# A decoder layer on one core: eighteen score units in front instead of twenty-two, the first shift ahead of four loads, and five places in another order

## The chip, the core and the metric

The kernel runs on one core of one Trainium2 chip. The core has TensorE (PE in the rows, its weight loads PEld), VectorE (DVE), ScalarE (ACT), GpSimd (POOL) and SyncE (SP). Each engine works through its own list of instructions in the order in which the program wrote them, and waits on semaphores that other engines or transfers raise. The metric is the device time of one execution in microseconds (us); before the change the median of 3 runs is 227.04 us (226.97 to 227.65).

## The reference

One decoder layer over 4 batches of 256 positions with 128 features, in fp32: self-attention of 16 heads of 8 features with relative positions, cross-attention of one head against a context, and a gated network of 512 hidden features. After each of the three the input is added and the sum normalised.

```python
x = _layernorm(x + attn(x, Wq, Wk, Wv, Wo, b_o, rel_k_emb, rel_v_emb))
x = _layernorm(x + xattn(x, ctx, ctx, mask, Wq, bq, Wk, bk, Wv, bv, Wo, bo))
x = _layernorm(x + ffn(x, w1, s1, w2, s2, h1, hs1, h2, hs2, w3, s3))
# attn: H = 16, dk = 8
scores = (Q @ K.T + Q . rel_k[clip(j - i, -32, 32)]) / sqrt(dk)
ctx = softmax(scores) @ V + softmax(scores) . rel_v[clip(j - i, -32, 32)]
# ffn
h = silu(x @ w1.T * s1) * (x @ w2.T * s2)
h = gelu(h @ h1.T * hs1); h = gelu(h @ h2.T * hs2); return h @ w3.T * s3
```

## The kernel before

The 1024 query rows are cut into two tiles of 512 (`f` = 0, 1). The self-attention of a tile is cut into 16 units: one batch `b` and four heads `g` each, so there are 32 units (`UNITS`), and `unit(q)` gives tile, batch and heads of unit `q`.

Each unit is worked twice. First `natural(u)` computes its scores with the queries on the partitions (L608, two pairs of heads into banks 0 and 1) and the scores against the 66 relative positions (L617, bank 2), and VectorE's `maxima(u)` takes the row maxima of both (L1379, L1382). After four units `maxima` makes the shift, the negated row maximum, for two batches and half of the heads (L1389, L1391). The shift then travels: TensorE turns it (`turn_shift`, L588), ScalarE copies it (`copy_shift`, L985), GpSimd cuts it into three bf16 parts (`cut_shift`, L1198 to L1201), and after two such cuts SyncE writes the parts to memory and reads them back as rows of the stacked queries `q_st` (`place_shift`, L445 and L450). GpSimd's `flatten(q)` (L1220) gathers the stacked queries of a unit, and only then `scores(q)` (L629) can compute the scores a second time, transposed and with the shift already inside. VectorE adds the relative part (`add_relative`, L1407 and L1410), ScalarE takes the exponentials (`probabilities`, L994 and L998), GpSimd keeps the border (`keep_border`, L1226), and `values(q)` (L649) multiplies by the values, two units later (`LAG`). After four units ScalarE copies their result (`copy_values`, L1004), TensorE turns it (`turn_values`, L661) and VectorE keeps it (`keep_values`, L1417).

The program is written out by hand for each engine. `AHEAD` = 22 units of `natural` come in front, before the first `scores`. Behind the front units stand further steps (`STEPS_BEHIND`): the relative scores in 20 groups (`relative`, L576, and its copy `copy_relative`, L978; groups 0 to 9 are tile 0's, 10 to 19 tile 1's) and the projections of the cross-attention (`fold`, `kT`, `xv`). `flat`, which `flatten` fills, lies on the context's memory, so the first `flatten` waits for `xv`. From unit 0 on, `scores(q)`, `natural(q + 22)` and `values(q - 2)` take turns until `natural` is through; then `scores` and `values` go on alone.

The banks of PSUM that `scores`, the relative groups and the projections use come in two pairs, which `PAIRS` hands out alternately in program order; `pair_free` lets an item start when the item two places earlier in that list has been read. For a unit that means: its relative part added, and its first exponential taken.

From unit 16 on tile 0's own chain runs beside tile 1's units: the relative values (`relative_values`, L691), the heads (`turn_heads`, L700), `attention_out(0)` (L709), the first normalisation (L1465 to L1489, with GpSimd's `reciprocal_deviation`, L1235), `turn_x` (L720), `cross_q(0)` (L725), `cross_scores(0)` (L733), `mask_scores` (L1503), the softmax of the cross-attention (`cross_exp`, L1036) and `cross_values(0)` (L755). Then come the gates (L773) and the hidden layers (L788), most of the last 75 us. The weights of gates and hidden layers are each split into an upper and a lower part (`copy_gate_weights`, L1067, with GpSimd's `lower_gate_weights`, L1262; `copy_hidden_weights`, L1072, with VectorE's `lower_hidden_weights`, L1516).

SyncE's list is one queue: each of its transfers is issued behind all that were written before it, and a wait in it holds all that stand behind.

## Time and profile before

| | us |
|---|---|
| median of 3 runs | 227.04 (226.97 to 227.65) |
| the profiled execution's own time | 226.39 |
| its span, first to last instruction | 224.6 |
| PE busy | 195.4 (87%) |
| VectorE busy | 156.6 (70%) |
| ScalarE busy | 124.8 (56%) |
| GpSimd busy | 103.5 (46%) |
| mean granted clock of TensorE | 0.960 |

The busy share of an engine is an average over stages with different limits: an engine with a low share may be the one that all others wait for in one stage. A timeline row gives a start, a duration, the engine and line, what is written from what, and in square brackets the idle time ahead of it and what ended that. The chain of waits is followed back from the last instruction, so what stands in it set the end. A matmul's end is modelled, so differences of starts are safer than ends. "Granted clock" is TensorE's clock as a share of 2.4 GHz; 0.5 is the lower level of 1.2 GHz.

### The profile page before, as it was taken

What the parts mean: (1) busy time and instruction counts of PE and PEld (TensorE: products, weight loads), DVE (VectorE), ACT (ScalarE), POOL (GpSimd) and SP (SyncE); (2) the same over time, 40 slices, a digit from 0 to 9 for tenths busy, and PEclk for the clock granted to TensorE, in tenths of its full rate; (3) what the DMA queues carried; (4) which work ended last, traced back from release to release, by engine and by line L of the source; (5) the groups of instructions that cost most, each with busy time, mean ns of one, the idle gap of its engine ahead of it and who ended that gap; (6) DMA issues with size and microseconds to landing.
All of it is one profiled execution on the core that took longest, in us unless ns stands there. A gap on an engine that the chain in (4) does not pass through costs nothing.

```text
span 224.6 us, 4815 instructions
## 1 busy us (share of the span) xinstructions
PE 195.4 (87%) x1882; PEld 143.5 (64%) x1882; DVE 156.6 (70%) x351; ACT 124.8 (56%) x198; POOL 103.5 (46%) x156
## 2 busy tenths in 40 slices
PE   7985599998859797999878868999999999999990
PEld 4643357677737464766655646577877888787890
DVE  6798799999698997653988658679583264672024
ACT  4800048749944545785754796496734955654220
POOL 9207354147959484853798715280673030030003
PEclk9996589999997997999999999999999999999999
DMA  5376999910000000002250006020000000010001
GB/s 162 106 206 182 224 294 283 308 50 11 10 1 12 9 3 3 13 12 75 115 187 3 1 3 187 3 93 3 0 0 0 0 4 0 0 47 0 3 0 47
DMA packets 14438, 14.93 MB, mean 66 GB/s; under 512 B 1872, under 2 KB 11344, under 8 KB 14416
## 3 DMA queue, kind: packets, MB, share of 16 engines
q1 hardware_dynamic: 12928, 12.92, 19.6%
q10 hardware_dynamic: 1488, 1.71, 3.2%
q8 instruction: 15, 0.25, 0.5%
q14 instruction: 7, 0.06, 0.1%
HBM read 12.33 MB, written 2.29 MB: 65 GB/s over the span
## 4 chain that ended last, share of the span: by engine, by line
PE 44%; DVE 20%; ACT 10%; SPq 9%; POOL 9%; DMA 4%; issue 3%; POOLq 0%; DVEq 0%; ACTq 0%
PE ps L788 17%; PE ps L691 5%; DVE mq L1379 5%; PE ps L773 5%; PE ps L649 4%; SPq L382 3%; PE ps L629 3%; DMA m_way<-mt 3%; DVE R L1410 3%; ACT R L978 2%; POOL flat L1220 2%; PE ps L733 2%; PE ps L812 2%; PE ps L755 2%; SPq L417 2%
## 5 line engine op out<-in xcount | busy, mean ns | idle before, releaser
L1379 DVE TENSOR_REDUCE mq<-ps 128x2 f32<-128x512 f32 x64 | 41.0, 682 | 4.5 <-PE ps L608 4.3
L788 PE MATMUL ps<-hid,h_upper 128*128 128x512 f32 x128 | 41.0, 402 | 1.1 <-issue 0.5
L608 PE MATMUL ps<-k_st,q_st 128*128 128x256 bf16 x128 | 24.3, 303 | 8.0 <-DMA k_st<-k_way 4.7
L788 PEld LDWEIGHTS ps<-hid,h_upper 128*128 128x128 f32 x128 | 23.4, 188 | 7.3 <-DVE hid L1540 1.0
L788 PE MATMUL ps<-hid,h_lower 128*128 128x512 f32 x64 | 25.0, 390 | 0.0
L994 ACT ACTIVATE poth<-ps 128x512 f32<-128x512 f32 x32 | 19.0, 593 | 10.6 <-DVE ps L1407 10.4
L1235 POOL TENSOR_SCALAR rstd<-mv 128x2 f32<-128x2 f32 x12 | 3.1, 262 | 45.9 <-DVE mv L1483 45.6
L629 PE MATMUL ps<-flat,k_st 128*128 128x128 bf16 x256 | 20.5, 225 | 2.8 <-ACT poth L994 2.2
L1220 POOL COPY flat<-q_st 128x512 bf16<-128x512 bf16 x32 | 22.1, 694 | 0.0
L1410 DVE TENSOR_TENSOR R<-ps,R 128x512 f32<-128x512 f32 x32 | 21.8, 682 | 0.3
L608 PEld LDWEIGHTS ps<-k_st,q_st 128*128 128x128 bf16 x128 | 11.9, 119 | 15.8 <-DVE mq L1379 8.4
L629 PEld LDWEIGHTS ps<-flat,k_st 128*128 128x128 bf16 x256 | 15.7, 100 | 9.0 <-issue 6.3
L1226 POOL COPY Rx<-poth 128x128 f32<-128x128 f32 x32 | 11.1, 346 | 22.5 <-ACT poth L994 22.0
L998 ACT ACTIVATE R<-R 128x512 f32<-128x512 f32 x32 | 20.2, 631 | 0.5 <-DVE R L1410 0.4
L1407 DVE TENSOR_TENSOR ps<-ps,Rx 128x128 f32<-128x128 f32 x32 | 9.3, 290 | 14.3 <-PE ps L629 14.2
L978 ACT ACTIVATE R<-ps 128x1024 f32<-128x1024 f32 x16 | 15.4, 1030 | 4.5 <-PE ps L576 4.5
L1198 POOL CAST mt<-nmT 16x256 bf16<-16x256 f32 x8 | 6.1, 758 | 21.1 <-ACT nmT L985 13.6
L649 PE MATMUL ps<-R,vw 128*32 128x128 f32 x256 | 14.3, 297 | 1.3 <-ACT pvc L1004 1.3
L985 ACT ACTIVATE nmT<-ps 16x256 f32<-16x256 f32 x8 | 3.0, 370 | 22.5 <-PE ps L588 20.6
L649 PE MATMUL ps<-poth,vw 128*32 128x128 f32 x256 | 13.8, 286 | 0.0
L788 PEld LDWEIGHTS ps<-hid,h_lower 128*128 128x128 f32 x64 | 12.0, 188 | 2.6
L576 PE MATMUL ps<-q_st,table 128*128 128x128 bf16 x160 | 11.9, 218 | 2.0 <-ACT R L978 1.8
(152 smaller groups left out, 419.8 us busy)
## 6 DMA issues: line engine op xcount, KB each, us to landing
h_whole<-in_h SPq DMA_DIRECT2D x2, 1024.0 KB, 5.1
k_st<-k_way SPq DMA_DIRECT2D x12, 128.0 KB, 4.4
q_way<-q_part SPq DMA_DIRECT2D x4, 192.0 KB, 3.9
k_way<-k_part SPq DMA_DIRECT2D x4, 192.0 KB, 2.9
k_st<-k_way ACTq DMA_DIRECT2D x6, 128.0 KB, 4.6
q_st<-q_way SPq DMA_DIRECT2D x6, 128.0 KB, 4.4
slide<-in_relv SPq DMA_DIRECT2D x1, 768.0 KB, 6.8
xT_sb<-in_xT SPq DMA_DIRECT2D x2, 256.0 KB, 3.1
```

Of the source, the lines that this page charges most:

```text
L576: last = mm(ps[:, bank + e // 4, e % 4 * P:(e % 4 + 1) * P], table[:, at:at + P], q_st[:, f, :, :, k, :].rearrange("p h e b -> p e h b"), ...
L608: last = mm(ps[:, n % 2, e * S:(e + 1) * S], positions(f, b, h), keys(b, h), start=True, stop=True)
L629: last = mm(ps[:, at, k * P:(k + 1) * P], keys(b, h)[:, jh * P:(jh + 1) * P], queries(q, k), start=True, stop=True)
L649: last = mm(ps[32 * k:32 * k + 32, 7, q % G * P:(q % G + 1) * P], vw[:, at:at + 32], p, start=(side == 0), stop=(side == 1))
L691: last = mm(ps[32 * g:32 * g + 32, bank + e // 2, e % 2 * 256:e % 2 * 256 + 256], slide[:, u % 2, u // 2 * DK:(u // 2 + 4) * DK], p, start ...
L788: last = mm(ps[:, BANKS[f][o], :], h_part[layer][m][:, c:c + P], hid[f][:, layer, a, k, :], start=(k == 0 and n == 0), stop=(k == NO - 1 a ...
L978: run(to, ps[:, bank:bank + 2, :].rearrange("p n (k e m) -> p m e (n k)", k=4, e=2), ACT.Copy).then_inc(rel_copied, 1)
L994: run(poth[:, q % POTH].rearrange("p k i -> p (k i)"), ps[:, bank_of("unit", q) + 1, :], ACT.Exp, scale=float(DK) ** -0.5).then_inc(exp_ot ...
L998: run(tile, tile, ACT.Exp, scale=float(DK) ** -0.5).then_inc(exp_near, 1)
L1220: gp.tensor_copy(flat[:, q % FLAT], q_st[:, f, K4 * g:K4 * g + K4, :, :, b]).then_inc(flat_done, 1)
L1379: v.tensor_reduce(mq[:, at, h:h + 2], ps[:, n % 2, :].rearrange("p (h j) -> p h j", h=2), AX.X, ALU.max).then_inc(nat_read, 1)
L1410: v.tensor_tensor(tile, ps[:, bank, :].rearrange("p (k i) -> p k i", k=K4), tile, ALU.add).then_inc(near_added, 1)
```

## The change

`AHEAD` falls from 22 to 18. The relative groups 11 to 19 leave the front and stand behind single units instead (`REL_BEHIND`, on TensorE and ScalarE); group 10 is the last step in front. The bank for the second turn of values changes from 2 to 7, since bank 2 is in use for longer, and that turn and its keeping move to unit 10. `EARLY_SHIFTS`, the shifts that turn through bank 7, falls from 5 to 4 with `AHEAD`. SyncE places the first shift ahead of four loads. ScalarE's upper part of the gate weights moves from front unit 18 to unit 10. On GpSimd their lower parts move from the front to units 11 and 12, the slide's centring from unit 2 to unit 8, and the first `flatten` calls ahead of the last early cut. The five places are: `scores(q)` ahead of `attention_out(0)` and of `cross_q(0)`, `relative_values(1, 1)` ahead of the last `turn_values`, the upper part of the first hidden weights on ScalarE one place earlier, and its lower part and `cut_x(0)` on VectorE earlier.

```diff
-AHEAD = 22
+AHEAD = 18
...
     [("kT", 1)],
-    [("rel", 10), ("rel", 11)],
     [("xv", 0)],
     [("xv", 1)],
-    [("rel", 12), ("rel", 13)],
-    [("rel", 14), ("rel", 15)],
-    [("rel", 16), ("rel", 17)],
-    [("rel", 18), ("rel", 19)]]
-REL_BEHIND = {}
+    [("rel", 10)]]
+REL_BEHIND = {0: 11, 1: 12, 3: 13, 4: 14, 5: 15, 7: 16, 8: 17, 9: 18, 11: 19}
-TURN_BANK = (7, 2, 2, 2, 2, 2, 2, 7)
+TURN_BANK = (7, 7, 2, 2, 2, 2, 2, 7)
@@ SyncE
             stack_second_queries()
+            place_shift(0, 0)
             sp.dma_start(g_whole[:, W1:W2], w1).then_inc(ld_gates, 16)
             sp.dma_start(g_whole[:, W2:], w2).then_inc(ld_gates, 16)
             sp.dma_start(slide[:], relv).then_inc(ld_slide, 16)
             sp.dma_start(w3_sb[:], w3.rearrange("(k p) o -> p k o", p=P)).then_inc(ld_w3, 16)
-            for f in range(2):
-                for half in range(2):
-                    place_shift(f, half)
+            place_shift(0, 1)
+            for half in range(2):
+                place_shift(1, half)
@@ TensorE
             for q in range(UNITS):
+                if q == 31:
+                    turn_probabilities(0, 1)
+                scores(q)
                 if q == 25:
                     attention_out(0)
                 if q == 28:
                     cross_q(0)
-                if q == 31:
-                    turn_probabilities(0, 1)
-                scores(q)
                 if q + AHEAD == UNITS:
                     turn_shift(2 * B - 1)
-                if q in (6,):
+                if q in (6, 10):
                     turn_values(q // G - 1)
...
-                if q in (11, 14, 18, 22, 26):
-                    turn_values(1 if q == 11 else q // G - 1)
+                if q in (14, 18, 22, 26):
+                    turn_values(q // G - 1)
...
             values(UNITS - 1)
+            relative_values(1, 1)
             turn_values(2 * B - 1)
-            relative_values(1, 1)
@@ ScalarE
-                if u == 18:
-                    copy_gate_weights()
...
                 if q == 29:
-                    copy_hidden_weights(0, 0)
                     cross_exp(0, 0)
...
+                if q == 10:
+                    copy_gate_weights()
...
+                if q == 28:
+                    copy_hidden_weights(0, 0)
@@ GpSimd
-            for n in range(B):
+            for n in range(EARLY_SHIFTS - 1):
                 cut_shift(n)
-            lower_gate_weights(0)
-            lower_gate_weights(1)
             for q in range(FLAT):
                 flatten(q)
-            for n in range(B, EARLY_SHIFTS):
-                cut_shift(n)
+            cut_shift(EARLY_SHIFTS - 1)
...
-                if q == 2:
+                if q in (11, 12):
+                    lower_gate_weights(q - 11)
+                if q == 8:
                     centre_slide()
@@ VectorE
-                if q in (6, 12):
-                    keep_values(q // G - (1 if q == 6 else 2))
+                if q in (6, 10):
+                    keep_values(q // G - 1)
...
+                if q == 29:
+                    lower_hidden_weights(0, 0)
             keep_values(6)
-            lower_hidden_weights(0, 0)
-            lower_hidden_weights(0, 1)
             moments(1, 0, 0)
             moments(1, 0, 1)
             normed(1, 0, 0)
             normed(1, 0, 1)
+            lower_hidden_weights(0, 1)
+            cut_x(0)
             keep_values(2 * B - 1)
             sum_reciprocal(1)
-            cut_x(0)
```

What this moves on the engines is seen at three places. Most lines of the changed program lie 2 to 4 lower in number than the same lines before. First SyncE behind the second tile's stacked queries (`q_st<-q_way`); `m_way<-mt` and `q_st<-m_way` are a shift's way out and back. Before:

```order
L417 DMA q_st<-q_way 16x16x256 x6
L437 DMA g_whole<-in_w 128x512
L438 DMA g_whole<-in_w 128x512
L439 DMA slide<-in_relv 128x1536
L440 DMA w_sb<-in_w 128x4x128
L445 DMA m_way<-mt 16x3x256 x2
L450 DMA q_st<-m_way 6x8x256 x2
```

SyncE at the same place now:

```order
L413 DMA q_st<-q_way 16x16x256 x6
L437 DMA m_way<-mt 16x3x256 x2
L442 DMA q_st<-m_way 6x8x256 x2
L448 DMA g_whole<-in_w 128x512
L449 DMA g_whole<-in_w 128x512
L450 DMA slide<-in_relv 128x1536
L451 DMA w_sb<-in_w 128x4x128
```

The first shift's four transfers, with their two waits, stand ahead of the gates' weights, the slide and the last weights (`w_sb<-in_w` here).

Next TensorE at the first `scores` (`ps<-flat,k_st`), with `natural` (`k_st,q_st` and `table,q_st` x4) and the relative groups (`q_st,table`, x8 for one group). Before, from the nineteenth front unit's relative groups on:

```order
L576 MATMUL ps<-q_st,table 128x128 x16
L588 MATMUL ps<-con,negm 16x128 x2
L608 MATMUL ps<-k_st,q_st 128x256 x4
L617 MATMUL ps<-table,q_st 128x66 x4
L576 MATMUL ps<-q_st,table 128x128 x16
L629 MATMUL ps<-flat,k_st 128x128 x8
L608 MATMUL ps<-k_st,q_st 128x256 x4
L617 MATMUL ps<-table,q_st 128x66 x4
L629 MATMUL ps<-flat,k_st 128x128 x8
L608 MATMUL ps<-k_st,q_st 128x256 x4
```

TensorE at the first `scores` now, from the second part of `xv` on:

```order
L539 MATMUL ps<-xw_sb,ctx_sb 128x128 x4
L586 MATMUL ps<-con,negm 16x128 x2
L606 MATMUL ps<-k_st,q_st 128x256 x4
L615 MATMUL ps<-table,q_st 128x66 x4
L574 MATMUL ps<-q_st,table 128x128 x8
L627 MATMUL ps<-flat,k_st 128x128 x8
L606 MATMUL ps<-k_st,q_st 128x256 x4
L615 MATMUL ps<-table,q_st 128x66 x4
L574 MATMUL ps<-q_st,table 128x128 x8
L627 MATMUL ps<-flat,k_st 128x128 x8
L606 MATMUL ps<-k_st,q_st 128x256 x4
L615 MATMUL ps<-table,q_st 128x66 x4
```

The first `scores` stands behind front unit 17 instead of 21, and one relative group stands between each of the first units and the next.

Last, TensorE at unit 25: `con,catt` is `turn_heads(0)`, `w_sb,cattT` is `attention_out(0)`, `R,vw` and `poth,vw` are `values`. Before:

```order
L649 MATMUL ps<-poth,vw 32x128 x4
L700 MATMUL ps<-con,catt 128x128 x4
L709 MATMUL ps<-w_sb,cattT 128x128 x4
L629 MATMUL ps<-flat,k_st 128x128 x8
L649 MATMUL ps<-R,vw 32x128 x4
```

TensorE at unit 25 now:

```order
L647 MATMUL ps<-poth,vw 32x128 x4
L698 MATMUL ps<-con,catt 128x128 x4
L627 MATMUL ps<-flat,k_st 128x128 x8
L707 MATMUL ps<-w_sb,cattT 128x128 x4
L647 MATMUL ps<-R,vw 32x128 x4
```

`attention_out(0)` stands behind `scores(25)`; `cross_q(0)` has changed places with `scores(28)` in the same way.

## Rows read from the trace of the kernel before

**Rows 1.** Windows: busy us (instructions) of PE, PEld, DVE, ACT, POOL, clock, DMA.

```profile
51.44:60.59 9.15, 7.24 (x105) 6.28 (x104) 6.78 (x14) 9.13 (x11) 8.20 (x11) 1.00 0.05 13
60.59:87.02 26.43, 20.96 (x299) 14.52 (x296) 25.44 (x57) 13.56 (x25) 17.72 (x33) 0.94 0.02 5
```

**Rows 2.** Chain of waits, 41 to 51 us: start, duration, what.

```profile
41.00 6.44 DMA m_way<-mt
...
50.87 0.38 ACT nmT L985
```

**Rows 3.** Timeline, 39 to 61 us: first cut, last front units, xv, first add.

```profile
39.21 0.77 POOL L1201 TENSOR_TENSOR mt<-nm_rest,mt 16x256 bf16<-16x256 f32 x1
...
48.21 1.28 DVE L1379 TENSOR_REDUCE mq<-ps 128x2 f32<-128x512 f32 x2
...
49.77 1.29 DVE L1379 TENSOR_REDUCE mq<-ps 128x2 f32<-128x512 f32 x2
...
50.05 1.13 PE L541 MATMUL ps<-xw_sb,ctx_sb 128*128 128x128 f32 x8
...
60.59 0.30 DVE L1407 TENSOR_TENSOR ps<-ps,Rx 128x128 f32<-128x128 f32 x1 [0.83 <-PE ps L629]
```

**Rows 4.** Timeline, one unit of the mixed stretch, 81 to 84 us.

```profile
81.61 0.28 DVE L1407 TENSOR_TENSOR ps<-ps,Rx 128x128 f32<-128x128 f32 x1
81.75 0.33 PE L617 MATMUL ps<-table,q_st 128*128 128x66 bf16 x4
...
82.52 0.63 ACT L998 ACTIVATE R<-R 128x512 f32<-128x512 f32 x1
...
82.59 0.62 PE L629 MATMUL ps<-flat,k_st 128*128 128x128 bf16 x8
...
83.95 0.28 DVE L1407 TENSOR_TENSOR ps<-ps,Rx 128x128 f32<-128x128 f32 x1
```

**Rows 5.** Timeline, a unit behind a wait for the shift, 66 to 69 us.

```profile
66.75 0.41 PE L617 MATMUL ps<-table,q_st 128*128 128x66 bf16 x4 [0.47 <-ACT nmT L985]
...
68.11 1.03 PE L629 MATMUL ps<-flat,k_st 128*128 128x128 bf16 x8
```

**Rows 6.** Timeline, relative groups: copies of four, matmuls of two.

```profile
32.69 3.77 ACT L978 ACTIVATE R<-ps 128x1024 f32<-128x1024 f32 x4 [0.52 <-PE ps L576]
...
37.63 1.07 PE L576 MATMUL ps<-q_st,table 128*128 128x128 bf16 x16
```

**Rows 7.** Timeline, 87 to 98 us: unit 10's add, unit 13's scores, relative values.

```profile
87.02 0.28 DVE L1407 TENSOR_TENSOR ps<-ps,Rx 128x128 f32<-128x128 f32 x1
...
92.24 0.62 PE L629 MATMUL ps<-flat,k_st 128*128 128x128 bf16 x8
...
97.44 1.91 PE L691 MATMUL ps<-R,slide 128*32 128x256 f32 x32
```

**Rows 8.** Timeline, 116 to 140 us: the places of tile 0's chain.

```profile
116.35 0.59 ACT L994 ACTIVATE poth<-ps 128x512 f32<-128x512 f32 x1
116.50 1.16 PE L709 MATMUL ps<-w_sb,cattT 128*128 128x128 f32 x8 [0.69 <-ACT cattT L1020]
...
118.75 0.25 DVE L1483 BATCH_NORM_AGGREGATE mv<-stats 128x2 f32<-128x6 f32 x2
...
120.02 0.24 POOL L1235 TENSOR_SCALAR rstd<-mv 128x2 f32<-128x2 f32 x1
...
123.95 0.59 ACT L994 ACTIVATE poth<-ps 128x512 f32<-128x512 f32 x1
...
124.10 1.12 PE L725 MATMUL ps<-catt,xw_sb 128*128 128x512 f32 x2 [0.69 <-ACT catt L1020]
...
129.76 1.05 ACT L1072 ACTIVATE h_upper<-h_whole 128x1024 fp32r<-128x1024 f32 x1
...
135.90 2.35 DVE L1516 TENSOR_TENSOR h_lower<-h_whole,h_upper 128x1024 fp32r<-128x1024 f32 x2
...
139.19 0.66 PE L661 MATMUL ps<-con,pvc 128*128 128x128 f32 x4 [0.71 <-ACT pvc L1004]
```

More of the change, by code:

```diff
@@ L436, in _ @@
             stack_second_queries()
-            sp.dma_start(g_whole[:, W1:W2], w1).then_inc(ld_gates, 16)
-            sp.dma_start(g_whole[:, W2:], w2).then_inc(ld_gates, 16)
-            sp.dma_start(slide[:], relv).then_inc(ld_slide, 16)
-            sp.dma_start(w3_sb[:], w3.rearrange("(k p) o -> p k o", p=P)).then_inc(ld_w3, 16)
             def place_shift(f, half):
@@ L452, in place_shift @@
                                  ).then_inc(shift_placed[f][half], 16)
-            for f in range(2):
-                for half in range(2):
-                    place_shift(f, half)
+            place_shift(0, 0)
+            sp.dma_start(g_whole[:, W1:W2], w1).then_inc(ld_gates, 16)
+            sp.dma_start(g_whole[:, W2:], w2).then_inc(ld_gates, 16)
+            sp.dma_start(slide[:], relv).then_inc(ld_slide, 16)
+            sp.dma_start(w3_sb[:], w3.rearrange("(k p) o -> p k o", p=P)).then_inc(ld_w3, 16)
+            place_shift(0, 1)
+            for half in range(2):
+                place_shift(1, half)
             sp.wait_ge(relv_ready, 2)
```

## The prediction

> **What bounds the kernel now.** I read the windows first, then the chain of waits, then the timeline around the places the change names. The windows to look at are the two between VectorE's first maximum of front unit 18 (51.44 us) and its add of unit 10 (87.02), behind which no maxima are left [rows 1]. In the second, 60.59 to 87.02, VectorE is busy 25.44 of 26.43 us: maxima and adds take turns there and VectorE is the bound. In the first it idles 2.37 of 9.15 us while ScalarE is busy 9.13: ScalarE is late there, not VectorE. The chain says why [rows 2]: the write of the first shift takes 6.44 us, issued as it is behind four loads; the third cut waits for it, ScalarE's copy of the next shift (50.87) waits for the cut, and the relative copies, which stand behind that copy on ScalarE, hold the first scores. The first add comes at 60.59, after an idle 0.83 [rows 3]. From 87 us on VectorE has time to spare and TensorE, ScalarE and GpSimd wait for each other in turn. Behind 146 us the hidden layers are TensorE's, and nothing there changes but its start.
>
> **The sum** is made in the profiled execution's time, 226.39 us (span 224.6, and 1.8 around it that no edit touches). The median of the runs shown, 227.04, lies 0.65 above it, and I take the gain off the median.
>
> *The first shift.* The second cut ends at 39.98 [rows 3], so the write can leave at about 40.0 whatever stands in front; SyncE waits there, and the four loads behind it. It leaves hardly earlier than before; what goes is the traffic ahead of it. Its landing is bounded by 41 (at once) and 47.4 (as before). I take 43, since the second tile's stacked queries still lie ahead. From landing to ScalarE's copy of the next shift took 50.87 - 47.44 = 3.43 us [rows 2], so that copy is released at about 46.4 instead of 50.9. The four loads are late by some 6 us; their readers now stand at units 8 to 12, twenty us on, so I cost that at nothing.
>
> *The first scores.* `flatten(0)` needs the shift's reading back (about 47) and `xv`. The second part of `xv` ended at 50.05 + 1.13 = 51.2 behind front unit 17; it now stands behind unit 16, and a front unit is 49.77 - 48.21 = 1.56 us [rows 3], so it ends at about 49.6. Then come front unit 17, one relative group (1.07 / 2 = 0.54 [rows 6]) and `scores(0)`, by 51.4. VectorE ends unit 17 at 49.77 + 1.56 = 51.33, and I add 0.2 for `xv` standing right ahead of that unit: first add at 51.55, with no wait.
>
> *The mixed stretch.* Before, VectorE's busy time from 51.44 to 87.02 was 6.78 + 25.44 = 32.22 us [rows 1], for 14 maxima and 10 adds. Now it holds 14 maxima and 14 adds. One add costs the difference between a mixed unit, 83.95 - 81.61 = 2.34 [rows 4], and a front unit, 1.56: 0.78, four of them 3.1. The keeping of values moved here costs 0.3 (an estimate, by the 0.28 of the shortest VectorE row [rows 4]). Idle time was 2.37 + 0.99 = 3.36; the 2.37 belonged to ScalarE's delay and goes, and I keep 0.9. So the last maximum is through at 51.55 + 32.22 + 3.1 + 0.3 + 0.9 = 88.1, nearly where it was, but with 14 units added instead of 10. Bounds: no idle time (87.2), or all of the old (90.5).
>
> What covers the moved relative groups, unit by unit, against a period of 2.34 [rows 4]: TensorE's relative positions start 0.14 after the add, scores 0.84 later; with a group between (0.54) and the scores' 0.62 the next unit is ready at 2.14. The pairs of banks now alternate between unit and group, so a unit behind a group uses the pair of the unit just before and waits for its first exponential; that ends 0.91 after the add (82.52), and TensorE comes there at 1.52. ScalarE needs 0.59 [rows 8] + 0.63 [rows 4] + 3.77 / 4 = 0.94 [rows 6], together 2.16. Both fit, by 0.2 us. If that cover is gone, each of the nine groups costs what it lacks. GpSimd's cuts, gate parts and centring lie in units where it waits for exponentials; nothing.
>
> *Units alone.* Before, unit 13's scores started 92.24 - 87.02 = 5.22 behind unit 10's add, with the last shift's turn, copy and cut in between [rows 7]. Now units 14 to 16 stand so, and the relative values come where unit 13's scores were, 0.2 later for the border of unit 15: 88.1 + 5.4 = 93.5, against 97.44. That is 3.9 us earlier, and up to unit 24 the program is the same.
>
> *The five places* [rows 8]. `attention_out(0)` now waits for `scores(25)`, which by the bank rule needs unit 23's exponential; that stands on ScalarE behind the copy of the heads and ends at 116.94, so with 0.6 for scores `attention_out` starts at 117.5 instead of 116.50: 1.0 later. GpSimd covers a part: its first deviation began at 120.02 though the moments were ready at 119.0. The second half and unit 25's own add are not covered; I take 0.55 (bounds 0 and 1.05). `cross_q(0)` waits for `scores(28)`, hence for unit 26's exponential, which ends at 124.54: with 0.6 for scores it starts at 125.1 instead of 124.10, and I take 1.0. The hidden weights' copy (1.05 at 129.76) leaves the softmax's front: 0.95 back. `relative_values(1, 1)` fills TensorE's 0.71 of waiting at 139.19: 0.55 back after a change of kind of matmul, since the moments no longer wait for 2.35 of lower parts at 135.90, of which one half now lies beside the softmax. Sum: 0.55 + 1.0 - 0.95 - 0.55 = 0.05, taken as a loss of 0.1. Bounds: a gain of 0.5 (the first place hidden) and a loss of 2.0 (nothing given back).
>
> Together 3.9 less 0.1, rounded with the 0.05s to 3.9: 227.04 - 3.9 = **223.1 us**.
>
> **Rivals.**
>
> A, slower: the groups become the bound through TensorE's clock. Behind a wait for the shift the same instructions took twice as long: 68.11 - 66.75 = 1.36 instead of 0.84, scores 1.03 instead of 0.62 [rows 5, 4]; the clock was granted at 0.94 on average there [rows 1], so at 1.2 GHz for a part. At the lower level a group takes 1.07, and the first half of scores, which the add needs first, 0.52; the next unit is ready at 0.14 + 1.36 + 1.07 + 0.52 = 3.09, 0.75 over the period, nine times, 6.8 us: 229.9. It decides from 0.43 a group on (3.9 / 9). For it: each unit behind a group waits for the one before. Against: the groups fill TensorE's idle time, and the same stretch ran at full clock where units followed closely. In the Trainium skill, "TensorE: Matmul & The Clock Gate", section "A second HAM failure mode: psum-queue depth-cycling", a kernel that cycles through PSUM banks leaves TensorE idle often enough for its clock to swing between the levels; by that rule it would be this rival's 229.9. The low rows above agree in kind, though they follow a wait for ScalarE's copy and not for a bank.
>
> B, the places count in full: `attention_out` and `cross_q` cost 1.05 and 1.0, the weights' copy gives nothing back because ScalarE's next copy waits for `values(27)`, and TensorE's filled wait turns up at the next normalisation. That is 2.0 more than I take: 225.1. For it: all four lie on one chain. Against: GpSimd's late start.
>
> C, the change does not do what it says: the shift still lands at 47.4, since it lies behind the stacked queries. Then ScalarE's copy is at 50.9 as before, the first flattening no earlier, and the first add about 0.9 late: 224.0. Against: in the row the write landed with the loads ahead of it, not before.
>
> D, no change: the cover in the mixed stretch lacks some 0.4 us a group without any fall of the clock (semaphores between four engines that each have 0.2 us to spare): 9 x 0.43 = 3.9, 227.0.
>
> **How the numbers follow.** Forecast 0.64, own range 221.5 to 225.3 (idle time from none to all of the old, places from -0.5 to +2); A 0.08; B 0.12; C 0.06; D 0.10. About 0.3%, 0.7 us, is what a measurement of this kernel can tell from no change. Faster: 0.64 + 0.12 + 0.06 = 0.82; within 0.3%: D, 0.10; slower: A, 0.08. The range that should hold 8 in 10 runs from 221.2 to 226.3: the forecast's, B's and C's times, and D's and A's left out.
>
> **What would show it.** The write of the first shift lands by 44 and the first add starts near 51.6: else C. VectorE's idle time from there to the last maximum is about 1 us, its adds behind the groups 2.34 us apart, and the granted clock in that stretch no lower than 0.94: else A (clock low) or D (clock high, adds 2.7 apart). The relative values start near 93.5. `attention_out(0)` starts behind `scores(25)` with TensorE idle for over 1 us ahead of it; from the relative values to the first gate the stretch is as long as before within 0.5: else B. The prediction is wrong as a whole if the last maximum comes later than 92 us, or if the stretch from the relative values on grows by more than 2.

## The result, and the profile after the change

The changed kernel takes 221.02 us (median of four times, 220.88 to 221.70) against 227.01 of the kernel before (226.97 to 227.65): a ratio of 0.974, with a 95% interval from 0.971 to 0.976. The prediction was 223.1, with a range from 221.2 to 226.3. The gain is 6.0 us by these medians and was forecast at 3.9; the time lies 0.2 us below the range. With all the times on record, these and those of the experiments below, 87 of the kernel before and 11 of the changed one, the medians are 226.69 and 221.29, so the gain is 5.40. (Six more times of the kernel before, 228.57 to 230.62 us, are left out as executions in a slower state.) The profiled executions say less: 226.39 to 221.70, 4.69.

The windows of the changed kernel, with the columns of [rows 1], are here the mixed stretch from the first add to the last unit with a maximum behind it, the units alone, the relative values up to the turn of the heads, and from there to the hidden layers:

```profile
51.69:87.79 36.10, 30.50 (x501) 23.81 (x498) 35.73 (x81) 27.91 (x45) 27.46 (x48) 1.00 0.05 13
87.79:93.14 5.35, 3.74 (x71) 2.63 (x72) 2.89 (x8) 3.77 (x7) 4.18 (x9) 1.00 0.04 9
93.14:110.87 17.73, 15.82 (x280) 10.73 (x281) 11.41 (x22) 10.01 (x16) 10.30 (x16) 1.00 0.24 86
110.87:147.45 36.58, 31.22 (x371) 22.04 (x371) 26.78 (x68) 26.32 (x47) 21.24 (x32) 1.00 0.18 63
```

VectorE, the third of the busy times, works 35.73 of 36.10 us in the mixed stretch, and the granted clock there is 1.00, where the kernel before had 0.94 [rows 1]. The last two of these stretches in the kernel before:

```profile
97.44:115.16 17.72, 15.79 (x288) 10.54 (x281) 11.79 (x23) 11.06 (x18) 10.10 (x16) 1.00 0.25 81
115.16:152.17 37.01, 31.75 (x370) 22.10 (x371) 26.95 (x68) 26.31 (x47) 21.95 (x32) 1.00 0.19 63
```

So 4.30 us are gained up to the relative values (97.44 to 93.14), nothing from there to the turn of the heads, and 0.43 in the stretch that holds the five places. From the start of the hidden layers on both kernels need the same 72.4.

The timeline of the changed kernel at its first add, at the last unit with a maximum and at the relative values, to be held against [rows 3, 7] (start, duration, engine, line, what, and in brackets the idle time before it with its releaser):

```profile
49.69 1.84 POOL L1219 COPY flat<-q_st 128x512 bf16<-128x512 bf16 x3 [3.16 <-PE ps L539]
50.15 1.28 DVE L1377 TENSOR_REDUCE mq<-ps 128x2 f32<-128x512 f32 x2
51.69 0.29 DVE L1405 TENSOR_TENSOR ps<-ps,Rx 128x128 f32<-128x128 f32 x1
...
87.79 0.29 DVE L1405 TENSOR_TENSOR ps<-ps,Rx 128x128 f32<-128x128 f32 x1
...
93.14 1.24 PE L689 MATMUL ps<-R,slide 128*32 128x256 f32 x17 [1.38 <-ACT R L996]
```

The first add comes at 51.69 with no wait ahead of it; the flattening in front of it waits for `xv` on TensorE, not for the shift. The first shift's parts have been written to memory, and their reading back begins, at 43.20, where that was 47.45 before. SyncE at that place in the changed kernel:

```profile
40.57 1.44 SPq L437 DMA_DIRECT2D m_way<-mt  x2
43.20 1.68 SPq L442 DMA_DIRECT2D q_st<-m_way  x2
```

The slowest of the eight writes of shifts now takes 2.7 us to land, where the first one took 6.44 [rows 2]; the median of the eight is 1.9 us here and was 1.6.

### The profile page after: what moved, and what is told of

It is laid out like the page before. It is cut to its first block, busy times and chain, and to the rows that moved or that the text cites. A ratio compares the mean times of both kernels' runs of the same rounds, so it can differ in the third digit from the quotient of the medians.

```text
span 219.9 us, 4818 instructions
## 1 busy us (share of the span) xinstructions
PE 191.6 (87%) x1882; PEld 142.5 (65%) x1882; DVE 155.7 (71%) x351; ACT 124.2 (56%) x198; POOL 102.5 (47%) x156
## 4 chain that ended last, share of the span: by engine, by line
PE 53%; DVE 24%; ACT 7%; DMA 6%; issue 4%; SPq 3%; POOL 1%; ACTq 1%; POOLq 0%; DVEq 0%
PE ps L786 17%; DVE mq L1377 7%; PE ps L689 5%; PE ps L771 5%; PE ps L647 4%; DVE R L1408 4%; PE ps L627 4%; PE ps L606 4%; PE ps L574 2%; DMA k_st<-k_way 2%; DVE ps L1405 2%; DMA k_way<-k_part 2%; ACT R L976 2%; ACT poth L992 2%; PE ps L810 2%
## 5 line engine op out<-in xcount | busy, mean ns | idle before, releaser
L627 PE MATMUL ps<-flat,k_st 128*128 128x128 bf16 x256 | 19.6, 219 | 6.8 <-ACT poth L992 6.2
L627 PEld LDWEIGHTS ps<-flat,k_st 128*128 128x128 bf16 x256 | 15.1, 97 | 11.7 <-issue 10.2
L1225 POOL COPY Rx<-poth 128x128 f32<-128x128 f32 x32 | 10.2, 319 | 19.7 <-ACT poth L992 19.4
L976 ACT ACTIVATE R<-ps 128x1024 f32<-128x1024 f32 x16 | 15.9, 1024 | 5.4 <-PE ps L574 5.2
L647 PE MATMUL ps<-R,vw 128*32 128x128 f32 x256 | 13.6, 284 | 1.0 <-ACT pvc L1002 1.0
L1380 DVE TENSOR_REDUCE mr<-ps 128x4 f32<-128x264 f32 x32 | 13.4, 420 | 0.0
L574 PE MATMUL ps<-q_st,table 128*128 128x128 bf16 x160 | 12.5, 222 | 0.8 <-ACT R L976 0.6
```

The costliest lines, as they stand in the source:

```text
L574: last = mm(ps[:, bank + e // 4, e % 4 * P:(e % 4 + 1) * P], table[:, at:at + P], q_st[:, f, :, :, k, :].rearrange("p h e b -> p e h b"), ...
L627: last = mm(ps[:, at, k * P:(k + 1) * P], keys(b, h)[:, jh * P:(jh + 1) * P], queries(q, k), start=True, stop=True)
L647: last = mm(ps[32 * k:32 * k + 32, 7, q % G * P:(q % G + 1) * P], vw[:, at:at + 32], p, start=(side == 0), stop=(side == 1))
L976: run(to, ps[:, bank:bank + 2, :].rearrange("p n (k e m) -> p m e (n k)", k=4, e=2), ACT.Copy).then_inc(rel_copied, 1)
```

## The experiments

Each ran beside the kernel before on the same chip: e1 to e12 on one chip, e13 to e16 on a second, e17 and e18 on a third. The same instruction can have a line number that is two or so higher or lower from kernel to kernel; its operands name the place.

**e1 and e2: both kernels again.** No edit.

> The changed kernel as it is, a second time. The first profile of it gained 4.69 us against the profiled execution before (226.39 to 221.70), the medians 5.99 (227.01 to 221.02). Theory S (single executions scatter by which early stretches fall to the lower clock, and each profile is only one of them): a second profiled execution lies within 0.5 us of the timed median, near 221.0, with a front that is some 0.4 us shorter than in the first (first add 51.3 instead of 51.69). Theory P (the profiled execution of this kernel is always slower than its timed ones, that of before always faster): again 221.7, first add again at 51.7.

> The kernel before, a second time, with a profile of its own. Theory S: its profiled execution lies nearer 227.0 than 226.4, span about 225.2, and the place where it is longer than the first profile is a stretch at the lower clock. Theory P: 226.4 again, below all the timed ones, and then the 1.3 us between the profiles' gain and the medians' gain is a property of the profiles. Time ratio 1.000 either way.

e1 took 221.33 us at the median (221.04 to 221.87), its profiled execution 221.28; e2 took 226.66 (225.13 to 228.11), its profiled execution 226.03. The second pair of profiles gains 4.75, as the first did, and the medians 5.3. Theory S holds in the front (first add 51.01 instead of 51.69), but it doesn't explain the difference: both profiles of the kernel before lie below its median, and its times scatter over 3 us where those of the changed kernel keep within 1.

**e3: two of the five places back.**

```diff
-                scores(q)
                 if q == 25:
                     attention_out(0)
                 if q == 28:
                     cross_q(0)
+                scores(q)
```

> The changed kernel with attention_out(0) and cross_q(0) ahead of scores(25) and scores(28) again, all else as changed. By the traces the two places cost 1.5 us up to the cross scores (124.10 to 126.18 before was 2.08, 121.32 to 123.18 now 1.86; cross_scores gained 3.0 where turn_heads gained 4.29). Theory L (the loss is real and reaches the end, because the softmax, the cross values and the moments hang on one chain): 1.0 us faster, about 220.0, cross_exp near 125.7 instead of 126.75. Rival H (hidden: ScalarE's exponentials and the copy of hidden weights hold the softmax anyway): within 0.3 us of 221.0, cross_exp at 126.5 or later.

219.96 us (219.57 to 220.43), ratio to the kernel before 0.969 (0.966 to 0.972): 1.4 faster than the changed kernel. Theory L holds. `attention_out(0)`, the cross scores behind `cross_q(0)` and the start of their softmax in e3 and, behind them, in the changed kernel:

```profile
112.27 1.16 PE L707 MATMUL ps<-w_sb,cattT 128*128 128x128 f32 x8 [0.69 <-ACT cattT L1018]
...
121.93 1.99 PE L731 MATMUL ps<-kT,cattT 128*128 128x256 f32 x8
...
125.50 0.50 ACT L1034 ACTIVATE sc<-sc,smax 128x256 f32<-128x256 f32 x1
```

```profile
113.24 1.11 PE L707 MATMUL ps<-w_sb,cattT 128*128 128x128 f32 x8
...
123.18 1.99 PE L731 MATMUL ps<-kT,cattT 128*128 128x256 f32 x8 [0.20 <-ACT cattT L1020]
...
126.75 0.50 ACT L1034 ACTIVATE sc<-sc,smax 128x256 f32<-128x256 f32 x1
```

The turn of the heads stands at 110.92 in e3 and at 110.87 in the changed kernel. Measured from there, the changed kernel is 1.0 late at `attention_out(0)` and 1.3 late at the other two, and the 1.3 reaches the hidden layers: from the turn of the heads on e3 needs 35.26 us instead of 36.58.

```profile
110.92:146.18 35.26, 31.44 (x370) 22.22 (x371) 26.97 (x68) 26.29 (x47) 21.07 (x32) 1.00 0.20 66
```

**e4 and e12: all five places back, twice.** The edit of e3; `turn_values(7)` ahead of `relative_values(1, 1)`; and the weights' parts:

```diff
                 if q == 29:
+                    copy_hidden_weights(0, 0)
                     cross_exp(0, 0)
...
-                if q == 28:
-                    copy_hidden_weights(0, 0)
...
-                if q == 29:
-                    lower_hidden_weights(0, 0)
             keep_values(6)
+            lower_hidden_weights(0, 0)
+            lower_hidden_weights(0, 1)
...
-            lower_hidden_weights(0, 1)
-            cut_x(0)
             keep_values(2 * B - 1)
             sum_reciprocal(1)
+            cut_x(0)
```

> The changed kernel with all five places of tile 0's chain and of the weights' parts in the old order; units in front, shift and groups as changed. The recorded sum has the five places at a loss of 0.1 us: then 220.9. The two traces, read place by place (gain at turn_heads 4.29, at the hidden layers 4.72), have them at a gain of 0.43: then 221.4. Rival: they carry the part that the recorded sum is short of, 2 us: then 223.

> The changed kernel with all five places in the old order, a second time: two of its six times were 223.19 and 224.34 where the others were 221.5 to 221.8. Theory T (in the old order TensorE stands so often in the softmax of tile 0 that its clock falls there in some executions, at 1.6 to 2.8 us each; the new order has that less often): again one to three of six times above 222.5, and if one of them is the profiled one, the lower clock lies in 125 to 146 us. Rival Z (chance): all six within 221.3 to 222.0.

Medians 221.74 and 222.57. The profiled executions (221.47 and 221.56) need 37.0 us from the turn of the heads on, as the kernel before, so between these executions and the changed kernel's the five places gain 0.43. But six of the twelve times lie between 222.48 and 224.34 (the expectation of e18 counts five), and the mean of the twelve, 222.37, is 1.0 above the mean of the changed kernel's eleven (221.35). That speaks for theory T against chance, but neither profile fell on a long execution, so no trace shows where these six times were lost.

**e5: the kernel before with the first shift ahead of the loads, alone.**

```diff
+            place_shift(0, 0)
             sp.dma_start(g_whole[:, W1:W2], w1).then_inc(ld_gates, 16)
             sp.dma_start(g_whole[:, W2:], w2).then_inc(ld_gates, 16)
             sp.dma_start(slide[:], relv).then_inc(ld_slide, 16)
```

> The kernel before with one part of the change: place_shift(0, 0) ahead of the four loads. 22 units in front, groups and places as before. Theory F (ScalarE's wait for the shift was the 2.37 us that VectorE idled in 51.44 to 60.59): the write lands by 43.2, ScalarE copies the next shift near 46.5 instead of 50.9, the first add comes near 58.2, and the time falls by about 2.4. Rival N (the relative groups themselves hold the first scores, whenever the shift comes): the first add stays within 0.5 of 60.5 and the time within 0.5 of the kernel before.

226.70 us beside 226.65: ratio 1.000 (0.997 to 1.003). Rival N holds, and my reading of the chain falls. Of the profiled execution (230.46 us) only the front is read here: the third cut's beginning, ScalarE's copy of the shift, and its copies from there to the first exponential:

```profile
44.10 0.76 POOL L1198 CAST mt<-nmT 16x256 bf16<-16x256 f32 x1 [3.82 <-DMA m_way<-mt]
...
49.86 0.37 ACT L985 ACTIVATE nmT<-ps 16x256 f32<-16x256 f32 x1 [0.55 <-PE ps L588]
...
51.40 1.03 ACT L963 ACTIVATE v_nat<-ps 128x1024 f32<-128x1024 f32 x1 [1.17 <-PE ps L541]
52.57 1.94 ACT L978 ACTIVATE R<-ps 128x1024 f32<-128x1024 f32 x2
54.40 1.06 ACT L1067 ACTIVATE g_upper<-g_whole 128x1024 fp32r<-128x1024 f32 x1
55.35 3.77 ACT L978 ACTIVATE R<-ps 128x1024 f32<-128x1024 f32 x4
...
59.24 1.94 ACT L978 ACTIVATE Rx<-ps 128x1024 f32<-128x1024 f32 x2
...
60.90 0.30 DVE L1407 TENSOR_TENSOR ps<-ps,Rx 128x128 f32<-128x128 f32 x1 [0.83 <-PE ps L629]
```

The cut begins at 44.1, as hoped, and ScalarE's copy of the shift 1 us earlier than before. Then ScalarE waits for `xv`, which TensorE delivers behind the front units, and everything after it stands where it stood: the copy of `xv` at 51.40, where the kernel before has it at 51.22.

```profile
51.22 1.03 ACT L963 ACTIVATE v_nat<-ps 128x1024 f32<-128x1024 f32 x1
```

The shift's lateness was covered by `xv`. What fills ScalarE from there to the first add is the copies of eight relative groups, with the gate weights' upper part among them.

**e6: the kernel before with the five places alone.** The five edits of the change, as in e3 and e4, the other way round.

> The kernel before with the five places alone. From the two runs that put places back in the changed kernel: attention_out and cross_q cost 1.4, the rest gives back 1.8, so 0.4 us faster than the kernel before (the recorded sum: 0.1 slower). Rival: the weights' part depends on the loads being issued late and on the earlier front, then no gain or a loss of 0.5 or more.

225.61 us, ratio 0.996 (0.993 to 0.998): 1.0 faster than 226.65 by the medians, 0.7 by the means. From the turn of the heads to the hidden layers it needs 36.57, which is the changed kernel's 36.58: the places do the same in both kernels, 0.4 us in a trace, and 0.7 to 1.0 in the times.

**e7 and e11: more work for TensorE in the kernel before.** The table matmuls of some units are issued twice or three times (the same numbers are written again):

```diff
-                for k in range(K4):
+                for k in list(range(K4)) * (2 if u >= AHEAD else 1):    # e7
+                for k in list(range(K4)) * (3 if u >= 18 else 1):       # e11
                     last = mm(ps[:, 2, k * 66:k * 66 + 66], positions(f, b, K4 * g + k),
```

> The kernel before, with the table matmuls of the ten units of the mixed stretch issued twice (the second writes the same numbers again): TensorE gets some 0.33 us more work per unit and no result changes. Theory C (in the mixed stretch of the kernel before TensorE has so much idle time that its clock falls in some executions, and that is why its single times scatter from 225.1 to 228.3 while those of the changed kernel keep within 0.9): the clock in 60.6 to 87 is 1.00, the times scatter by no more than 1.5 us and their median is 0.5 to 1 lower, near 226. Rival X (the scatter has nothing to do with that stretch): same scatter, and the time unchanged or up to 3 us longer for the added work.

> The kernel before, with the table matmuls of its units 18 to 31 issued three times (the same numbers written again): four of these units lie in the stretch 51 to 60 us, where ScalarE's copies hold TensorE, ten in the mixed stretch. Theory C2 (the lower clock that every trace of this order shows in 60.5 to 72 us follows TensorE's waiting in 51 to 60): the clock in 60.5 to 70 is 0.95 or more instead of 0.83 to 0.90, the stretch from first add to relative values is 36.6 or shorter, and single times keep within 1.5 us. Rival X: the clock falls there as before, and the added work makes the kernel up to 2 us slower.

e7: 226.62, ratio 1.001 (0.998 to 1.004); the clock in the mixed stretch stays at 0.94. e11: 226.51, ratio 0.999 (0.996 to 1.002), but in its profiled execution (225.57) the clock is 1.00. The mixed stretch of e7 and of e11:

```profile
61.16:88.03 26.87, 22.07 (x339) 15.85 (x336) 25.81 (x57) 13.57 (x25) 17.71 (x33) 0.94 0.02 6
```

```profile
61.08:86.28 25.20, 21.77 (x379) 16.13 (x376) 24.81 (x57) 13.36 (x25) 17.00 (x33) 1.00 0.02 6
```

Theory C falls. Of C2 the part on the clock holds in one trace: with work also in the stretch where TensorE waited for ScalarE's copies, the mixed stretch keeps its clock and is 1.2 us shorter than the 26.43 of [rows 1]. One trace doesn't settle it: without any added work one execution in five keeps its clock there (e15). The part on the scatter falls: single times still run from 225.3 to 227.8, so the kernel before loses time in another place too.

**e8: the ten relative groups in a burst behind front unit 17.**

```diff
-    [("rel", 10)]]
-REL_BEHIND = {0: 11, 1: 12, 3: 13, 4: 14, 5: 15, 7: 16, 8: 17, 9: 18, 11: 19}
+    [("rel", n) for n in range(10, 20)]]
+REL_BEHIND = {}
```

> The changed kernel with all ten relative groups of tile 1 behind front unit 17, as a burst, and none between the units: 18 units in front, shift and places as changed. Theory M (the move of the groups beside VectorE's bound is what makes 18 units in front pay): ScalarE needs 9 x 0.94 = 8.5 us for the copies ahead of the first exponential, the first add can start beside them but the units cannot go on, and the time rises by 5 to 7, to about 227. Rival R (the gain is that of the shift and of fewer units in front alone): within 1 us of the changed kernel.

230.22 us, ratio 1.015 (1.011 to 1.019): 8.9 slower than e1. Theory M holds, but the 5 to 7 us that it expected were too few, as the whole burst counts and not only a part of it:

```profile
51.12 7.44 ACT L976 ACTIVATE R<-ps 128x1024 f32<-128x1024 f32 x8 [0.24 <-PE ps L574]
58.36 2.04 ACT L976 ACTIVATE Rx<-ps 128x1024 f32<-128x1024 f32 x2
...
60.11 0.30 DVE L1405 TENSOR_TENSOR ps<-ps,Rx 128x128 f32<-128x128 f32 x1 [8.40 <-PE ps L627]
```

The ten copies keep ScalarE 9.3 us, and with no maxima left in front VectorE idles 8.40 of them.

**e9: the first shift behind the four loads again, in the changed kernel.**

```diff
-            place_shift(0, 0)
             sp.dma_start(g_whole[:, W1:W2], w1).then_inc(ld_gates, 16)
...
             sp.dma_start(w3_sb[:], w3.rearrange("(k p) o -> p k o", p=P)).then_inc(ld_w3, 16)
+            place_shift(0, 0)
```

> The changed kernel with place_shift(0, 0) behind the four loads again, all else as changed. In the changed kernel GpSimd's flattening (49.69) waits for the second part of xv, not for the shift. Theory G (with the write landing at 47.4 the third cut ends at 50.8 and the flattening stands behind it on GpSimd, so the shift is worth what it is late there): flattening at 50.8, first add near 52.6, the time 0.9 to 1.1 longer, about 222.3. Rival 0 (the shift is hidden here as it proved to be in the kernel before, where it alone gave nothing): within 0.3 of 221.3. Rival L (the loads in front are the whole of the front's gain): 3 us or more longer.

223.40 us (221.92 to 224.63), 2.1 slower than e1; its profiled execution, 223.08, is 1.4 above the first profile of the changed kernel. Theory G has the place and the first add (52.6) right and the total too small:

```profile
50.67 0.75 POOL L1200 TENSOR_TENSOR mt<-nm_rest,mt 16x256 bf16<-16x256 f32 x1
51.34 1.79 POOL L1219 COPY flat<-q_st 128x512 bf16<-128x512 bf16 x3
...
52.53 0.30 DVE L1405 TENSOR_TENSOR ps<-ps,Rx 128x128 f32<-128x128 f32 x1 [1.27 <-PE ps L627]
```

The flattening stands behind the third cut, 1.65 later than in the changed kernel, and VectorE waits 1.27 for it. So the same edit is worth nothing in the kernel before and 1.4 to 2.1 here, where `xv` no longer covers it. Of the 1.4 in the traces 0.84 are the first add. The six times scatter over 2.7 us, though all five places are the new ones here.

**e10 and e18: what the other three places give.** Both have the edit of e3. e10 has also `turn_values(7)` ahead of `relative_values(1, 1)`; e18 has instead the weights' parts in the old order, as in e4.

> The changed kernel with attention_out(0) and cross_q(0) ahead of the scores (as in the run that took 219.96) and, besides, turn_values(7) ahead of relative_values(1, 1) again. The order of relative values and the weights' parts together were worth 1.78 there. Theory by the recorded sum: the order is worth 0.55, the weights' parts 0.95, so about 220.5 to 220.6. Rival W: the order alone is worth nothing, because TensorE's 0.71 of waiting turns up elsewhere (220.0). Rival O: it is worth 1.2 or more (221.2).

> The same version with the hidden weights' parts in the old order too, so that of the five places only relative_values(1, 1) ahead of turn_values(7) is left. If the places add up (order of relative values 0.77, weights' parts 0.98 in the tails), the tail is 35.26 + 0.98 = 36.24 and the median near 220.9. Whether the long executions of the old order (5 of 12 times 0.9 us or more above the lowest) come from the waiting ahead of turn_values(7) or from the softmax behind the weights' copy: none above 221.8 in the first case, one to three in the second.

e10: 220.95, between the recorded sum and rival O; rival W falls. From the turn of the heads on it needs 36.03 us, so the order of relative values is worth 0.77 in the trace, 1.0 to 1.3 in the medians (against e3 and e17). By the traces the weights' parts are then worth the rest up to 37.0: 0.96. The profiled execution (221.77) lost in another place: the windows of its mixed stretch and of the stretch from the turn of the heads on, then the scores behind the turn of the shift.

```profile
50.81:88.34 37.53, 31.93 (x501) 24.97 (x498) 36.10 (x81) 27.90 (x45) 27.39 (x48) 0.95 0.05 13
111.44:147.47 36.03, 31.51 (x370) 22.10 (x371) 26.95 (x68) 26.29 (x47) 21.02 (x32) 1.00 0.19 63
```

```profile
56.96 0.32 PE L615 MATMUL ps<-table,q_st 128*128 128x66 bf16 x4 [0.47 <-ACT nmT L983]
...
58.18 1.03 PE L627 MATMUL ps<-flat,k_st 128*128 128x128 bf16 x8
```

Up to unit 24 e10 is the changed kernel, which needs 36.10 us for the mixed stretch at a clock of 1.00. Behind the same wait of 0.47 us the changed kernel's scores take 0.62 at that place, and here they take 1.03, as in [rows 5].

e18: 221.19, where the sum of the tails gave 220.9. Its profiled execution is a long one (221.96), and it shows where: 37.71 us from the turn of the heads on instead of the 36.24 expected, with the clock at 0.95 (the window, and the timeline of TensorE in the softmax).

```profile
110.06:147.77 37.71, 33.17 (x370) 23.39 (x371) 27.09 (x68) 26.29 (x47) 22.68 (x32) 0.95 0.18 61
```

```profile
126.23 1.91 PE L741 MATMUL ps<-con,sc 128*128 128x128 f32 x8 [0.70 <-ACT sc L1034]
128.75 0.65 PE L627 MATMUL ps<-flat,k_st 128*128 128x128 bf16 x8 [0.61 <-ACT poth L992]
...
130.34 1.12 PE L659 MATMUL ps<-con,pvc 128*128 128x128 f32 x4
131.25 2.60 PE L753 MATMUL ps<-v_nat,xn 128*128 128x128 f32 x16
```

The turn of values takes 1.12 where it takes 0.66, the cross values 2.60 where they take 1.95: TensorE's clock has fallen behind two waits for ScalarE in the softmax. One of six times lies above 221.8, as the expectation has it for the softmax behind the weights' copy.

**e13 to e16: three more executions of the kernel before, one of the changed kernel.** No edits.

> The kernel before, one more profiled execution. Both traces of it so far lie at 226.03 and 226.39, below its median of 226.7 over 70 times, and its times reach 228.3. Theory T2 (a longer execution of it has a stretch at the lower clock in the softmax of tile 0, 125 to 146 us, as the one trace at 230.46 of this order had): an execution above 227 shows that stretch longer than 37.0 us from the turn of the heads to the hidden layers. Theory M2 (it loses in the mixed stretch): the same 37.0 there, and more than 36.9 us from the first add to the relative values. Theory F2 (in the front, where the loads run): a first add later than 61.2.

> The kernel before, one more profiled execution, for the same question: T2, over 37.0 us from the turn of the heads to the hidden layers; M2, over 36.9 us from the first add to the relative values; F2, a first add later than 61.2.

> The kernel before, one more profiled execution, for the same question: T2, over 37.0 us from the turn of the heads to the hidden layers; M2, over 36.9 us from the first add to the relative values; F2, a first add later than 61.2.

> The changed kernel, one more profiled execution. By T2, M2 and F2 alike it keeps within 220.9 to 221.9, with 41.4 to 41.7 us from the first add to the relative values and 36.6 from the turn of the heads to the hidden layers; an execution above 222 would say that it has the loss of the kernel before too, only seldom.

226.15, 226.32, 227.51 and 221.90. The execution of 227.51 (e15) is longer than the others. First its windows of the mixed stretch and of the stretch from the turn of the heads on, then the timeline of TensorE in the softmax of tile 0, in e15 and, behind it, in e13:

```profile
61.26:86.76 25.50, 19.95 (x299) 13.49 (x296) 25.29 (x58) 13.57 (x25) 17.73 (x33) 1.00 0.02 5
...
114.74:153.27 38.53, 33.25 (x370) 23.37 (x371) 27.12 (x68) 26.31 (x47) 22.98 (x32) 0.96 0.19 61
```

```profile
130.94 1.91 PE L743 MATMUL ps<-con,sc 128*128 128x128 f32 x8 [0.70 <-ACT sc L1036]
133.47 0.91 PE L629 MATMUL ps<-flat,k_st 128*128 128x128 bf16 x8 [0.62 <-ACT poth L994]
135.32 1.12 PE L661 MATMUL ps<-con,pvc 128*128 128x128 f32 x4
136.23 2.33 PE L755 MATMUL ps<-v_nat,xn 128*128 128x128 f32 x16
```

```profile
131.08 1.91 PE L743 MATMUL ps<-con,sc 128*128 128x128 f32 x8 [0.70 <-ACT sc L1036]
133.60 0.61 PE L629 MATMUL ps<-flat,k_st 128*128 128x128 bf16 x8 [0.61 <-ACT poth L994]
134.72 0.66 PE L661 MATMUL ps<-con,pvc 128*128 128x128 f32 x4
135.21 1.95 PE L755 MATMUL ps<-v_nat,xn 128*128 128x128 f32 x16
```

The waits are the same in both; in e15 the clock falls behind them, and the stretch takes 38.53 instead of 36.97. T2 holds for this execution. F2 holds too, narrowly: its first add stands at 61.26, 0.7 to 0.9 late. M2 doesn't: its mixed stretch is the shortest of the five traces of this kernel (before, e2, e13 to e15), 25.50 at a clock of 1.00, where the other four have 26.4 or so at 0.94. The changed kernel in e16 has its usual 36.56 from the turn of the heads on; its 221.90 is a first add at 51.92.

**e17: the version of e3 again.**

> The version with attention_out(0) and cross_q(0) ahead of the scores, a second time. Theory (the tail from the turn of the heads to the hidden layers is 35.26 here against 36.58 in the changed kernel, whatever the execution; single times differ by the front alone): 1.3 us below the changed kernel again, 219.6 to 220.6 in every execution. By the theory that the lower clock in the softmax of tile 0 comes with TensorE's waiting there, none of six times lies above 221; if the two places brought it back, some do, by 1.5 or more.

219.66 us (219.10 to 220.24), ratio 0.969 (0.966 to 0.972). Over both runs twelve times between 219.10 and 220.43, none far out. The tail is 35.27 us, as in e3, and none of the times lies above 221; two lie below the 219.6 expected. This version beats both kernels, the changed one by about 1.5 us.

## Why the prediction was right or wrong, step by step

**Right in place and nearly in size.** The first add was forecast at 51.55 with no wait and came at 51.69; the write landed ahead of the loads, so rival C falls (e9 shows what it would have cost: 1.4 to 2.1; the 0.9 that I gave it is about the first add's part alone). The last unit with a maximum was forecast at 88.1 and came at 87.79; the adds behind a group are 2.33 to 2.37 apart (51.69 and 54.02; 59.10, 61.47 and 63.80), and longer only where VectorE also makes a shift between them (54.02 to 56.77). So TensorE's and ScalarE's cover held and rivals A and D fall. The stretch to the relative values was forecast at 5.4 and is 5.35 (5.58 in e1, at a clock of 0.69). `attention_out(0)` and `cross_q(0)` were priced at 1.55 together and cost 1.3 in the traces (36.58 against 35.26), 1.4 in the times of e3; rival B's other half, that the weights' copy gives nothing back, falls.

**Wrong: "the 2.37 belonged to ScalarE's delay and goes", with the shift as its cause.** The 2.37 did go, but not with the shift: e5 takes the shift's lateness away and leaves the first add at 60.90. ScalarE was late because `xv`, then the copies of eight groups and the gate weights' copy stood ahead of the first exponential, and e8 shows what ten copies cost in front of eighteen units: 8.9 us. I followed the chain to the wait that came last and didn't ask what stood next behind it. That the term came out right all the same is luck: the change moves the groups too.

**Wrong in size: "I keep 0.9" of idle time in the mixed stretch.** It is 36.10 - 35.73 = 0.37. I took the old stretch's 0.99 for a property of the pipeline. It was the price of the lower clock: e15 has the same program at a clock of 1.00 and idles 25.50 - 25.29 = 0.21. The other way round, e10 has the changed kernel's program in this stretch at 0.95 and idles 37.53 - 36.10 = 1.43. So the idle time goes with the clock of the execution, in either order. The 0.37 is most of the 0.4 by which the gain up to the relative values, 4.30, passes the forecast 3.9.

In the Trainium skill, "TensorE: Matmul & The Clock Gate", section "A second HAM failure mode: psum-queue depth-cycling", a TensorE that idles briefly between groups of matmuls, in a kernel that cycles through PSUM banks, swings between its two clock levels and loses throughput. I had made it rival A's rule for the changed kernel. The traces show such a swing in the mixed stretch of the kernel before (0.94 in four of five executions), behind the wait for the shift's copy [rows 5] and not behind a bank, and none there in the three executions of the changed one (1.00).

That the groups keep the clock up by filling TensorE's waits is likely but not shown: e10 has the same groups in the same places and its clock fell there. Of the nine traced executions with this front and this stretch (the changed kernel, e1, e3, e4, e10, e12, e16 to e18) it is the only one.

**Wrong in size: the five places "taken as a loss of 0.1".** They gain 0.43: 1.3 lost in two places instead of 1.55, 0.96 given back by the weights' parts (forecast 0.95), and 0.77 by the order of relative values (forecast 0.55, which took 0.16 off TensorE's wait of 0.71 for a change of kind of matmul; no row stands behind that). That is 0.5 us.

**Wrong: "I take the gain off the median".** This step, the largest miss, holds only if the profiled execution and the median lie alike in each kernel. They don't: the profile of before lies 0.3 below the median of its 87 times, and the first profile of the changed kernel 0.4 above that of its eleven, so the times gain 0.7 more than these two profiles. The sum of the misses is then 0.8 in the profiled execution's own time (4.69 instead of 3.9), 0.7 here, and 0.6 of scatter: 227.04 stands 0.35 above the median of all times, 221.02 stands 0.27 below. Together they are the 2.1 us between 223.1 and 221.02.

Two things stand behind the 0.7. The kernel before loses, in some of its executions and not in the first profile, 1.6 us more in the softmax of tile 0 (e15); none of the eleven times of the changed kernel is long enough to hold such a loss. By the means, the five places are worth 1.0 us in the changed kernel (e4 and e12) and 0.7 in the kernel before (e6), where a trace has 0.4, so 0.3 to 0.6 us of the gain, each uncertain by 0.3, can be put down to them that the profile of before doesn't show. And the first profile of the changed kernel has a late front: its first add is at 51.69, and the nine executions with this front have it from 50.81 to 51.92, 51.32 on average. How the 0.7 is shared between the two isn't shown.

**What of it stays open.** That the weights' copy ahead of the softmax's exponentials is what lets the clock fall is supported by e18 (old weights' parts, one execution caught) and by the absence of such times in e3 and e17 (new weights' parts, none of twelve), but no trace separates it from chance for each place. The places aren't the only source of long executions: e10, with the new weights' parts, has times up to 222.26, with its profiled loss in the mixed stretch, and e9, with all five new places, has times from 221.92 to 224.63. Why the kernel before runs its mixed stretch at 1.00 in one execution of five, and e10 at 0.95 where its like run at 1.00, wasn't found. Of e9's 2.1 us the trace shows 1.4.

The forecast's own low end, 221.5, was built from the profiled execution's gain with the most favourable bounds, and 221.2 left only 0.3 us for what a profile happens not to show. (The upper end doesn't follow from its bounds: all of the old idle time and a loss of 2 add up to 227.5, not 225.3. The result doesn't touch it.)

## What to carry to other kernels

A wait that ends a chain is worth only what lies between it and the next one behind: before pricing its removal, look for what its waiter would wait for next (here `xv` and the groups' copies, which covered the shift until the change took the cover away). Work that an engine does ahead of the bound, such as ten copies on ScalarE, can be spread through the stretch where another engine is the bound, as long as the units behind it stay on their period. A single profile is one execution: here the same program idled 0.21 us in a stretch in one execution and 0.99 in another, with TensorE's clock, so such idle time is no fixed price of the schedule. Several profiles of the kernel before, taken ahead of the forecast, would have shown how far one profile can lie from the median.

## What the runs showed of the hardware that was not expected

With the same instructions and the same waits ahead of them (0.70 and 0.62 us for ScalarE), TensorE's clock fell in one execution of the kernel before and not in another; the sixteen matmuls of the cross values then took 2.33 us instead of 1.95, and the stretch 1.56 longer. In e15 the mixed stretch ran at a clock of 1.00 and the softmax at a lower one, in the other four traces it was the other way round. In the same way the clock fell behind the turn of the shift in e10 and not in the changed kernel, with a wait of 0.47 us in both. The first write of 24 KB took 6.44 us to land behind 1.5 MB of loads on SyncE, and the slowest of the eight such writes took 2.7 us when the first was issued ahead of them.
